# Seeding the second-pass score bank with the mask by a ScalarE copy instead of a mask matmul

## The diff under test

In the second pass ScalarE writes the turned mask into the bank with a copy, and TensorE's matmul of scores less maxima accumulates onto what stands there. The copy for step `s + 2` stands directly behind the exponential of step `s`, which reads the same bank; those of steps 0 and 1 stand ahead of the loop. TensorE waits for the semaphore `seeded` in place of `probs`. The first pass keeps its mask matmul.

```diff
+            def mask_seed(s):
+                copy(bank[:, LESS_RING[s % 2], :].rearrange("p (j n) -> p j n", j=HPG),
+                     never[:, 1, :].unsqueeze(1).broadcast_to([P, HPG, S])).then_inc(seeded, 1)
+
             minus_maxima(0)
+            act.wait_ge(ready_bf, 2)
+            act.wait_ge(row_max, MAX_BANKS)
+            mask_seed(0)
+            act.wait_ge(x_new[1][0], PAIRS + 1)
+            mask_seed(1)
...
                     act.wait_ge(less_mm, s + 1)
                     a.activation(ET[:, s % 4, :, :], bank[:, LESS_RING[s % 2], :], ACT.Exp,
                                  scale=DH ** -0.5).then_inc(probs, 1)
+                    if s + 2 < STEPS:
+                        act.wait_ge(probs, s + 1)
+                        mask_seed(s + 2)
...
                 if gr == 0:
                     pe.wait_ge(maxima_in[b % HELD], 64 * (b // HELD) + 64)
-                if s >= 2:
-                    pe.wait_ge(probs, s - 1)
-                elif s == 1:
-                    pe.wait_ge(x_new[1][0], PAIRS + 1)
-                mm(o, ident_bf[:], never[:, 1, :].unsqueeze(1).broadcast_to([P, HPG, S]), stop=False)
-                mm(o, kst[attn_rows, b % HELD, gr // 2, gr % 2, :], qst[attn_rows, b % HELD, gr // 2, :], False, True).then_inc(less_mm, 1)
+                pe.wait_ge(seeded, s + 1)
+                t.matmul(o, kst[attn_rows, b % HELD, gr // 2, gr % 2, :], qst[attn_rows, b % HELD, gr // 2, :], start=False, stop=True,
+                         skip_group_check=True).then_inc(less_mm, 1)
```

More of the change, by code:

```diff
@@ L238, in flamingo_kernel @@
         score_mm, row_max, mT_mm, mT_high, mT_low = (sem(n) for n in ("score_mm", "row_max", "mT_mm", "mT_high", "mT_low"))
-        less_mm, probs, av_mm = (sem(n) for n in ("less_mm", "probs", "av_mm"))
+        seeded, less_mm, probs, av_mm = (sem(n) for n in ("seeded", "less_mm", "probs", "av_mm"))
         inv_den, att_set, aT_mm, aT_high, aT_low, o_mm = (
```

## The program it belongs to

```python
query = query.reshape(b, n, 32, 16).transpose(0, 2, 1, 3).reshape(b, 8, 4, n, 16)
key   = key.reshape(b, s, 8, 16).transpose(0, 2, 1, 3)
value = value.reshape(b, s, 8, 16).transpose(0, 2, 1, 3)
scores = jnp.einsum('bghnd,bgsd->bghns', query, key) / 16 ** 0.5
scores = jnp.where(mask, scores, jnp.finfo(scores.dtype).min)
attention = jax.nn.softmax(scores, axis=-1)
out = jnp.einsum('bghns,bgsd->bghnd', attention, value)
...
return out @ w_out.T
```

## The kernel as it stood

| quantity | value |
| --- | --- |
| time, median of 3 runs | 450.62 us |
| profiled execution's own time | 450.81 us |
| its span in the profile | 449.0 us |
| TensorE matmul busy | 417.7 us (93%) |
| TensorE weight load busy | 325.4 us (72%) |
| VectorE busy | 252.1 us (56%) |
| ScalarE busy | 158.2 us (35%) |
| GpSimd busy | 135.0 us (30%) |

### Its profile

One profiled execution on the slowest core, in us unless ns is written; L12 is line 12 of the kernel. 1 busy time (PEld: TensorE's weight loads), 2 busy tenths in 40 slices (PEclk: granted clock), 3 DMA queues, 4 the chain that ended last, 5 costly groups with the idle time before them and its releaser, 6 DMA issues.

```text
span 449.0 us, 6843 instructions
## 1 busy us (share of the span) xinstructions
PE 417.7 (93%) x2320; PEld 325.4 (72%) x2320; DVE 252.1 (56%) x780; ACT 158.2 (35%) x374; POOL 135.0 (30%) x174
## 2 busy tenths in 40 slices
PE   5779889999999988999999999999999999899996
PEld 2445445456888877888889878878878887778884
DVE  3668898898676654443544544353454342564442
ACT  3656668665246214332323232221222222111100
POOL 2555554758554417888300000000000000000000
PEclk9989999999999999999999999999999999999999
DMA  5744545201233345546422140111100000000001
GB/s 203 225 121 149 183 146 169 67 3 47 94 118 121 115 147 155 177 143 197 126 96 61 56 142 18 44 55 48 33 1 28 0 25 0 25 0 26 0 23 48
DMA packets 21987, 38.56 MB, mean 86 GB/s; under 512 B 5800, under 2 KB 9640, under 8 KB 21056
## 3 DMA queue, kind: packets, MB, share of 16 engines
q1 hardware_dynamic: 19888, 31.10, 21.7%
q0 software_dynamic: 1776, 6.95, 5.0%
q10 hardware_dynamic: 288, 0.07, 0.1%
HBM read 25.29 MB, written 8.39 MB: 75 GB/s over the span
## 4 chain that ended last, share of the span: by engine, by line
PE 62%; DVE 8%; ACT 3%; issue 2%; DMA 1%; SPq 1%; DVEq 0%; ACTq 0%
PE bank L1276 58%; PE bank L1286 3%; DVE mx L1071 2%; DVE qp L894 1%; ACT qp L642 1%; DMA q_turn<-qp 1%; DVE X L1164 1%; SPq L449 1%; DVE WQ L894 0%; DVE xn L1063 0%; ACT WQ L642 0%; DMA kst<-k_turn 0%; DVE kp L996 0%; ACT kp L737 0%; DVE xT L894 0%
## 5 line engine op out<-in xcount | busy, mean ns | idle before, releaser
L1071 DVE TENSOR_REDUCE mx<-bank 128x4 f32<-128x512 f32 x64 | 43.8, 690 | 62.3 <-PE bank L1276 61.9
L842 ACT ACTIVATE ET<-bank 128x512 f32<-128x512 f32 x64 | 38.2, 597 | 100.7 <-PE bank L1276 100.6
L1276 PEld LDWEIGHTS bank<-vx,ET 128*128 128x128 f32 x512 | 67.3, 192 | 4.4
L1276 PE MATMUL bank<-vx,ET 128*128 128x119 f32 x512 | 67.0, 272 | 0.0
L507 POOL TENSOR_TENSOR var_eps<-mv,eps 128x1 f32<-128x1 f32 x8 | 1.5, 192 | 188.2 <-DVE mv L890 188.2
L1276 PE MATMUL bank<-never,ident_bf 128*128 128x512 bf16 x128 | 49.7, 388 | 4.6 <-DVE mx L1071 3.8
L1276 PE MATMUL bank<-MA,qp 128*128 128x512 f32 x192 | 49.2, 402 | 1.7 <-DVE X L1164 1.7
L1276 PE MATMUL bank<-MB,WQ 128*128 128x512 f32 x192 | 48.6, 402 | 1.7 <-DVE WQ L894 1.5
L1276 PEld LDWEIGHTS bank<-MB,WQ 128*128 128x128 f32 x192 | 35.0, 188 | 10.2 <-DVE WQ L894 3.0
L1276 PEld LDWEIGHTS bank<-MA,qp 128*128 128x128 f32 x192 | 34.6, 188 | 9.0 <-DVE X L1164 2.4
L1276 PE MATMUL bank<-qst,kst 100*128 100x512 f32 x64 | 37.5, 586 | 0.0
(11 more groups left out here) (148 smaller groups left out, 741.9 us busy)
## 6 DMA issues: line engine op xcount, KB each, us to landing
qst<-q_turn SPq DMA_DIRECT2D x96, 64.0 KB, 2.0
q_turn<-qp SPq DMA_DIRECT2D x4, 1024.0 KB, 4.4
kst<-k_turn SPq DMA_DIRECT2D x96, 32.0 KB, 1.8
ctx_s<-in_ctx SPq DMA_DIRECT2D x8, 256.0 KB, 3.0
X<-in_x SPq DMA_DIRECT2D x8, 256.0 KB, 3.5
spectra<-spectra SPq DMA_DIRECT2D x16, 128.0 KB, 2.4
ctx_s<-in_ctx_turned SPq DMA_DIRECT2D x8, 256.0 KB, 3.4
k_turn<-kp SPq DMA_DIRECT2D x4, 512.0 KB, 2.8
```

Source lines behind the costliest of these rows:

```text
L842: a.activation(ET[:, s % 4, :, :], bank[:, LESS_RING[s % 2], :], ACT.Exp, scale=DH ** -0.5).then_inc(probs, 1)
L1071: v.reduce_max(mx[:, b % 2, :, r, 2 * half:2 * half + 2].rearrange("p e j -> p j e"), max_bank(b, n).rearrange("p (j e s) -> p j e s", j=2 ...
L1276: return t.matmul(o, l, r, start=start, stop=stop)
```

## Expected

TensorE was taken to bound the stretch: 64 removed matmuls at 0.20 us gain 12.8 us, less about 1 us for grown waits and delayed ScalarE work, so 450.6 - 12 = 438.6 us, range 435.2 to 442.8.

## Measured

The edit saved 1.5% of the run time.

The changed kernel takes 443.76 us (median of 4 runs, 442.26 to 447.56) against 450.88 us before: ratio 0.985, 95% interval 0.981 to 0.990. It is faster by about 7 us, where 12 were forecast, and lies 1.0 us above the range.

The account below looks back on a forecast made before the run.

Parts of the forecast that it names:

- TensorE bounds the stretch, and work taken off it moves the end: Second pass: TensorE, busy 31.57 of 35 us early and 49.05 of 50 later, sets the time; the last experts shift too.
- The saving per step: Second pass on TensorE: each of 64 removed mask matmuls gains 0.20 us, 12.8 us in all.
- The copies on ScalarE cost nothing beyond idle time: Second pass: 64 ScalarE copies of 0.60 us, some 50 us with waits, mostly fill idle time and add no new TensorE wait.
- I subtract about 1 us for both: About 1 us off the saving, for TensorE's existing row-maxima waits growing and ScalarE work behind the copies coming later.
- The other side of the forecast: ScalarE's longer step delays negated maxima and high parts, TensorE stands 0.25 us more per step than gained: 453.5 us; slower 0.05.

## Looking back

### Why the prediction was right in its sign and wrong in its size

The main cause of the outcome: the removed matmuls freed the expected time on TensorE (14.9 us measured, 12.8 estimated), and half of it turned into longer waits for chains of other engines that TensorE's own work had covered. TensorE's busy time fell by 14.9 us, its waits from 160 us on rose by 7.3 us, from 11.5 to 18.8, and the span fell by 7.0. The forecast was 438.6 us, and 443.76 were measured.

- "TensorE bounds the stretch, and work taken off it moves the end": half true. TensorE was busy for 31.57 of 35 us early and for 49.05 of 50 us later, and that was read as a bound with little slack on the other side. A high busy share says how little TensorE waits, not how far ahead of their deadlines the others are. Many chains ended only just ahead of the matmul that needs them. For instance the matmuls of the gated expert values waited for them five times for 0.26 to 0.29 us after the change and for less than 0.15 us each, if at all, before it in the same places: there the new wait is as long as the removed slot of 0.23 us, and the step gained nothing.
- The saving per step: the estimate was 0.20 us, 12.8 us in all. A step that does not wait became shorter by 0.21 to 0.25 us, which is the 0.23 us slot; for 64 steps 14.7 us. This term was a little too small.
- The copies on ScalarE cost nothing beyond idle time: right but for one step. They took 0.60 us each, 38.4 us in all, with 2.0 us of idle time ahead of them, where some 50 us had been set down. With the copies kept and the mask matmul put back the kernel took 451.83 us against 451.18, ratio 1.0006 (0.9987 to 1.0025); with the copies taken away and the saving kept it took 443.84 us against the changed kernel's 443.76. The traces leave them 0.6 to 0.7 us, in one step of the last sequence: there the copy stands ahead of the router's exponential, and the addition to `X` that hangs on it came later by that.
- The failed step is "I subtract about 1 us for both", for waits that grow and for what stands behind the copies. It should have been about 7 us. The busy shares gave the step no ground: the list of TensorE's waits shows where it stands already, but not where a chain ends just in time. Only the waits seen before, and of these only those for row maxima, were allowed to grow. The 7.3 us, by what TensorE waits for, are:
  - row maxima, 2.8 us. In seven places that waited before, the wait grew by 0.22 to 0.24 us each, the whole slot, 1.6 us in all. The rest is a new wait of 1.42 us in the first sequence, where VectorE operations ahead of the maximum met GpSimd's weight work and took longer. Two further kernels reached that stretch about 1 and 2 us later, one with the addition to `X` moved, one with the mask matmul kept in the first six steps: there the two steps concerned waited 0.35 us together in place of 1.57. This part, about 1.2 us, hangs on the moment and is chance; without it the waits would have risen by some 6.1 us, and the forecast had 1.
  - the addition to `X`, 1.9 us. Behind the router matmul VectorE first chooses the experts and then adds. The wait grew from 0.84 to 1.30 us, two slots of 0.23, once from 0.83 to 1.31, and a third one of 0.93 us appeared, 0.67 of which are the copies' (without them it is 0.26 us). With the addition moved ahead of the choice all three were gone and those steps were 2.9 us shorter; that kernel's median, 442.96 us, is too near to the 443.76 of the changed one to show it by itself.
  - the turned expert input, 1.3 us, of which 0.97 in one place: ScalarE waits there for a store of 1,024 KB to land and then overwrites its source, and ahead of that store SyncE issues ten other transfers, back to back. From the first of these to the copy 9.63 us passed before and 9.66 after, a fixed time in which four of the removed matmuls had stood (4.10 and 4.13 of it lie behind the issue of the store itself); TensorE's wait went from 1.07 to 2.04 us. Neither a tile of its own for the copy nor an earlier issue of the store was tried.
  - the gated expert values, 1.3 us, the five waits named above.

How the four groups of waits divide is read from one trace of each kernel. That they come from the saving and, but for 0.67 us, not from the copies is shown by the two kernels that did one part alone.

The other side of the forecast, a slower kernel because ScalarE's longer step delays its other work, did not come: where the copies ran without the saving, the median stood 0.65 us above that of before. Its time of 453.5 us does not follow from its own words either. 0.25 us more per step than is gained would end at 450.6 + 16.0 = 466.6 us; 0.25 us per step against a gain of 0.20 would end at 453.8.

### What to carry to other kernels

When work is taken off the busiest engine, ask at each place where it is released by another engine how long that chain ran from its own last matmul and how much of its work lay between: a place whose margin is below the saving gives only that margin, and a place that already waits gives nothing at all. A chain that spans several steps loses the cover of all of them, as the one that grew by 0.97 us shows. Here 64 slots of 0.23 us were worth half, and the busy share of 90 to 98% did not tell. Two kernels with one half of the change each, the saving without the new work and the new work without the saving, name the cause with one comparison.

### What the runs showed of the hardware that was not expected

TensorE's clock fell behind some of its waits, and not in every run. In the kernel that keeps the saving and has no copies TensorE stood 2.06 us for the turned expert input, up to 258.84 us. Its windows show (five busy times with their counts, for TensorE's matmuls, its weight loads, VectorE, ScalarE and GpSimd; the number behind them is the granted clock):

```profile
256.00:260.00 4.00, 1.94 (x17) 1.73 (x17) 1.29 (x2) 1.13 (x3) 0.00 (x0) 1.00 0.49 164
260.00:264.00 4.00, 4.00 (x21) 3.73 (x20) 3.24 (x18) 1.72 (x4) 0.00 (x0) 0.61 0.18 53
264.00:268.00 4.00, 4.00 (x28) 3.48 (x28) 1.75 (x4) 1.19 (x2) 0.00 (x0) 0.97 0.28 74
```

TensorE was busy for 1.94 of 4 us in the first window and for all of the next, and in that next one the granted clock was 0.61 of full speed, 0.50 in each microsecond from 261 to 264: the lower level, 1.2 GHz of 2.4. The two steps there took 1.5 us longer than in the changed kernel's profiled execution, which had the same wait (2.04 us) and a clock of 1.00. Of the four traces with a wait of 2.03 to 2.06 us at that place three have the drop; the two with 1.07 and 1.11 us, of the kernel before and of the one with both the copies and the mask matmul, have not. But a wait need not have grown for it: TensorE stands 1.66 us for `X` behind the attention in all six traces, and in two of them, one without the saving, the clock is at the lower level for some 3.4 us soon after, and that part of the kernel takes 1.6 us longer (74.5 us from the last exponential to the end in place of 72.9). A wait can thus cost its length and, some of the time, about 1.5 us behind it. That the longer wait makes the drop likelier is what four traces against two suggest, and no more. This is part of why the times of one kernel lie 2.2 to 5.3 us apart here, and why 0.8 us between two medians decides nothing.

VectorE and GpSimd held each other up on operations that read and write on-chip memory. VectorE's normalisation of 128x512 elements, begun 0.19 us behind a GpSimd operation, took 1.38 us in place of 0.53; a GpSimd operation begun 0.15 us behind the same VectorE operation took 2.75 us in place of 1.29. By the Trainium skill (Trainium Architecture — The Big Picture, section "What this means for kernel authors") the port pair that the two share is the only one on the engines' side that contends, and it is an exclusive lock and not a split of bandwidth. The traces agree: the engine that came first kept its usual 1.29 or 0.53 us. One thing goes beyond that: the GpSimd operation of 2.75 us, once held up, stood through two more VectorE operations that had begun after it and kept their 0.67 us each.
